# Dequantising rounds moved from GpSimd to VectorE, context values set out in the first part, and new instruction orders

## The chip, the cores and the metric

The kernel runs on one core of one Trainium2 chip. The metric is the device time of one execution in microseconds, as the median of the runs. The engines are TensorE (PE in the profile, with PEld for its weight loads), VectorE (DVE), ScalarE (ACT), GpSimd (POOL) and SyncE (SP), which only issues transfers here.

## The reference, cut to what matters

```
x: 8 x 256 x 256,  ctx: 8 x 64 x 256,  mask: 8 x 64
x = x + attention over ctx (softmax of normalised x against ctx, masked)
x = x + FFN with fp4-quantised weights: gelu(LN(x) @ q(up) + b) @ q(down) + b
# second attention: 16 heads of 128, 4 key/value heads, rope, rms norm
q, k, v = LN(x) @ wq, wk, wv;   k_ctx, v_ctx = ctx @ wk_ctx, wv_ctx
probs = softmax([q.k_ctx, causal q.k] / sqrt(128));  x = x + (probs @ [v_ctx, v]) @ wo
# last FFN, weights quantised in blocks of 64 to 5 bits
for s in 16 shrink factors:   # search: which scale has the least squared error
    scale = max|w| / 15 * s;  deq = clip(round(w / scale), -15, 15) * scale
w' = w + (clip(round(w / best), -15, 15) * best - w)
x = x + relu(LN(x) @ w_fc'.T)**2 @ w_proj'.T
```

## The kernel before

The program is two blocks with a barrier of all engines between them. Most products are made of three bf16 (or fp16) products of high and low parts, to keep float32 accuracy, so for each matrix a "high" copy is made by ACT and a "low" remainder by DVE. Every engine has its own list of calls, written out by hand or by a planner; an engine runs its list in order and each call waits on semaphores for what it needs. The lists are the only thing that sets the order of work.

**The first block (`block_ab`)** does the first attention, the fp4 FFN, the keys and values of the context, the splitting of the weights of the second attention, and half of the search for the shrink factor: `find_round` and `find_square` on ACT, `find_distance` and `find_total` on DVE. The raw weights go through a staging tile `stage_f`; `wc_hi` and `wc_lo` hold the context's split key/value weights, `ctx_hi` and `ctx_lo` the context. `ctx_rest(u)` on DVE makes the low parts `vf_lo` of the context's values; `piece_low(m)` on ACT ends the splitting of weight piece m, of 28.

**The second block (`block_cd`)** begins with the tile `vc`, in which the context's values stand zero-padded to 128 rows, for the two query tiles in different halves: DVE fills 64 rows by 8192 bf16 elements with zeros twice (`memset`, lines 3004 and 3124), and SP copies `vf_hi` and `vf_lo` into the other rows with eight transfers (line 3362). `values(0)` on PE waits for all of that (lines 1899 and 1900). Then a loop of 58 turns runs the second attention, software-pipelined: `project_q`, `squares_q`, `rope_q` (DVE, line 2681), `rotate_q` (POOL), `turn_q`, `score`, `maxima` (DVE), `biases` (POOL), `exps` (ACT), `inverses` and `rests` (DVE), `highs` (ACT), a transposing transfer, `values`, `finish`. Steps are numbered 0 to 63, a step holding two heads.

After step 50 the loop gives way to lists written out call by call, in which the last 14 steps of attention are woven together with the last FFN. For each of eight chunks q of its weights (128 x 512):

1. `deq_unit(q)` on DVE (line 3049) divides by the scale.
2. `deq_round(q)` on POOL rounds and clips, in two instructions (lines 2533 and 2536); the second waits for the first.
3. `deq_scale(q)` on DVE (line 3064) multiplies by the scale.
4. `w_change(q)` on POOL (lines 2541 and 2544) subtracts and adds the raw weight.
5. `w_turn(q)` on PE transposes, `w_high(q)` on ACT and `w_low(q)` on DVE split.

The FFN itself runs over four groups i of four row tiles: `stat(i)` on DVE, `deviation(i)` and `normed(i)` (line 2526) on POOL, `z_turn(i, h)` on PE, `z_high` on ACT, `z_low` on DVE, then for eight k `up(i, k)` on PE (line 1973, six matmuls of 512 columns), `rectify` and `g_high` on ACT, `square` and `g_rest` (line 3114) on DVE, `down(i, k)` on PE (line 1989, twelve matmuls of 256 columns), and `add_ffn(i)` on DVE. `normed(i)` overwrites one tile, so it waits for both `z_turn` of the group before. `down(0, 4)` to `down(0, 7)` wait for the chunk that is made last, q = 7.

POOL's list from the last steps of attention on, before:

```
normed(0) rotate_q(63) biases(60,0) biases(60,1) biases(61,0) deq_round(0) deq_round(1) w_change(0)
biases(61,1) w_change(1) biases(62,0) biases(62,1) deq_round(2) biases(63,0) w_change(2) biases(63,1)
deq_round(3) w_change(3) deq_round(4) deq_round(5) w_change(4) w_change(5) deviation(1) normed(1)
deq_round(6) w_change(6) deq_round(7) w_change(7) deviation(2) normed(2) deviation(3) normed(3)
```

## Time and profile before

| | |
|---|---|
| median of 3 runs | 892.83 us (891.16 to 894.59) |
| profiled execution, its own time | 888.71 us |
| its span, first to last instruction | 886.9 us |
| TensorE clock granted, mean | 0.922 of 2.4 GHz |
| first block | 0 to 255.2 us |
| loop of the second block and its last steps | 255.5 to about 785 us |
| last FFN, woven in from 760 us on | to 883.6 us, then the last store |

Times in the rows are microseconds from the span's start. "Busy" is the time in which an engine works on an instruction; an instruction's duration includes time in which it is held up by another engine at the same memory port, and neighbouring instructions overlap by some 0.08 us.

### The profile page before, as it was taken

How to read it: one execution, taken by the hardware profiler on the slowest of the kernel's cores; microseconds unless marked ns; L12 is line 12 of the kernel's file. 1: busy time of each engine (PE TensorE's matmuls, PEld its weight loads, DVE VectorE, ACT ScalarE, POOL GpSimd, SP SyncE). 2: the span in 40 equal slices, each digit the busy share in tenths (PEclk: the TensorE clock that was granted, in tenths of full speed). 3: DMA queues.
4: the chain of work that ended last, by engine and by line, in shares of the span. 5: the costliest groups of instructions: out<-in, count | busy, mean ns of one | idle time of the engine just before them, and what ended most of it. 6: DMA issues, size and time to landing. Idle time of an engine off the chain costs nothing. (4 is left out here: it accounts for less than half of the span.)

```text
span 886.9 us, 19482 instructions
## 1 busy us (share of the span) xinstructions
PE 723.6 (82%) x5915; PEld 519.3 (59%) x5980; DVE 776.1 (88%) x1794; ACT 715.0 (81%) x2233; POOL 496.6 (56%) x887
## 2 busy tenths in 40 slices
PE   2774796688627799999999999999997977767997
PEld 2333574455314577777777777777775756443765
DVE  4799889888898999999999999999998998645654
ACT  2562799999957999999999999999998966633442
POOL 5632550265438666666666666666657578987300
PEclk9685896899758999999999999999999999988999
DMA  9412000002041454454445445444453344500001
GB/s 252 161 48 95 1 1 1 1 6 91 0 86 19 72 82 82 81 84 86 78 89 84 82 86 78 90 78 87 82 77 75 67 84 107 96 1 1 24 25 48
DMA packets 171559, 59.68 MB, mean 67 GB/s; under 512 B 155584, under 2 KB 169152, under 8 KB 171200
## 3 DMA queue, kind: packets, MB, share of 16 engines
q1 hardware_dynamic: 168528, 55.68, 31.8%
q10 hardware_dynamic: 2928, 2.75, 1.1%
q8 instruction: 49, 0.80, 0.4%
q14 instruction: 54, 0.44, 0.2%
HBM read 16.46 MB, written 2.10 MB: 21 GB/s over the span
## 5 line engine op out<-in xcount | busy, mean ns | idle before, releaser
L2188 ACT ACTIVATE c_p_s<-c_p_s,c_nbias,c_qrms 128x192 f32<-128x192 f32 (+1 forms) x256 | 207.5, 1077 | 7.8 <-POOL c_nbias L2511 7.8
L2201 ACT ACTIVATE c_parts<-c_p_s,c_rinv 128x192 bf16<-128x192 f32 (+1 forms) x256 | 160.3, 1007 | 5.7 <-DVE c_rinv L2728 5.6
L2188 ACT ACTIVATION_READ_ACCUMULATOR c_p_s<-c_p_s,c_nbias,c_qrms 128x1 f32 x256 | 162.4, 742 | 0.0
L112 ACT ACTIVATE off<-off,back 128x512 f32<-128x512 f32 x128 | 128.8, 1033 | 5.1 <-DVE off L105 5.0
L98 ACT ACTIVATE near<-mag,fifteen 128x512 uint8<-128x512 f32 x128 | 127.8, 1023 | 2.2 <-PEq L137 2.2
L2160 ACT ACTIVATE c_junk<-c_p_q 128x128 bf16<-128x128 f32 x256 | 103.0, 837 | 10.6 <-PE c_p_q L1838 10.6
L2737 DVE SCALAR_TENSOR_TENSOR c_parts<-c_p_s,c_rinv,c_parts 128x192 bf16<-128x192 f32 (+1 forms) x256 | 111.2, 479 | 0.1
L2511 POOL TENSOR_TENSOR c_nbias<-c_smax,c_qrms 128x2 f32<-128x2 f32 x128 | 27.9, 218 | 129.2 <-DVE c_smax L2719 128.9
L1887 PE MATMUL c_p_s<-c_kT,c_qT_hi 128*128 128x128 bf16 (+1 forms) x512 | 99.4, 246 | 0.0
L2160 ACT ACTIVATION_READ_ACCUMULATOR c_junk<-c_p_q 128x1 f32 x256 | 96.9, 765 | 0.0
L2719 DVE TENSOR_REDUCE c_smax<-c_p_s 128x1 f32<-128x192 f32 (+1 forms) x256 | 95.9, 418 | 0.5 <-PE c_p_s L1887 0.5
L105 DVE SCALAR_TENSOR_TENSOR off<-mag,near 128x512 f32<-128x512 f32 x128 | 89.5, 709 | 2.9 <-ACT near L98 2.8
L118 DVE TENSOR_REDUCE err<-off 128x8 f32<-128x512 f32 x128 | 84.7, 674 | 3.1 <-ACT off L112 3.0
L2446 POOL TENSOR_TENSOR c_rot<-c_rc,c_rs 128x512 f32<-128x512 f32 x64 | 81.4, 1272 | 2.0 <-DVE c_rs L2686 1.8
L1934 PE MATMUL c_p_y<-wo_hi,vf_hi 128*128 128x256 bf16 x256 | 70.9, 277 | 10.9 <-DVE vf_lo L2755 7.6
L2463 POOL TENSOR_TENSOR c_rms<-c_mean,neghalf 128x5 f32<-128x5 f32 x64 | 76.3, 1192 | 0.5
L2179 ACT CAST c_qT_hi<-c_p_xq 128x512 bf16<-128x512 f32 x64 | 71.5, 1117 | 3.9 <-PE c_p_xq L1867 3.9
L2211 ACT CAST vf_hi<-c_p_o 128x512 bf16<-128x512 f32 x64 | 72.0, 1125 | 2.0 <-PE c_p_o L1916 2.0
L1934 PE MATMUL c_p_y<-wo_lo,vf_hi 128*128 128x256 bf16 x256 | 71.0, 277 | 0.0
L1934 PE MATMUL c_p_y<-wo_hi,vf_lo 128*128 128x256 bf16 x256 | 71.0, 277 | 0.0
L1885 PE MATMUL c_p_s<-kcT_hi,c_qT_hi 128*128 128x64 bf16 x256 | 49.1, 192 | 19.5 <-DVE c_parts L2737 13.3
L1887 PE MATMUL c_p_s<-c_kT,c_qT_lo 128*128 128x128 bf16 (+1 forms) x256 | 63.1, 246 | 0.0
(260 smaller groups left out, 2765.3 us busy)
## 6 DMA issues: line engine op xcount, KB each, us to landing
X<-in_x ACTq DMA_DIRECT2D x4, 512.0 KB, 11.4
a_stage_f<-in_wq SPq DMA_DIRECT2D x1, 2048.0 KB, 7.6
a_stage_f<-in_wo SPq DMA_DIRECT2D x1, 2048.0 KB, 8.2
c_pT<-c_parts SPq DMA_TRANSPOSE x128, 3.3
out<-X SPq DMA_DIRECT2D x8, 256.0 KB, 2.5
a_stage_f<-in_up SPq DMA_DIRECT2D x2, 512.0 KB, 8.8
a_stage_f<-in_down SPq DMA_DIRECT2D x2, 512.0 KB, 12.8
mag<-in_w_fc SPq DMA_DIRECT2D x1, 1024.0 KB, 15.2
```

The costliest lines, as they stand in the source:

```text
L98: self.nc.scalar.activation(self.near(n), self.mag(u), ACT.Relu, bias=self.sb["fifteen"][:, 0:1], scale=-float(INVERSES[self.first + b])). ...
L105: self.nc.vector.scalar_tensor_tensor(self.off(n), self.mag(u), -float(INVERSES[self.first + b]), self.near(n), ALU.mult, ALU.subtract).th ...
L112: self.nc.scalar.activation(self.off(n), self.off(n), ACT.Square, bias=self.sb["back"][:, x:x + 1], scale=float(SHRINKS[x])).then_inc(self ...
L118: self.nc.vector.tensor_reduce(self.sb["err"][:, self.first + b, u * self.CB:(u + 1) * self.CB], self.off(n).rearrange("p (a b) -> p a b", ...
L1887: last = nc.tensor.matmul(own, q[x], k[y], start=False, stop=m == 2, skip_group_check=True)
L1934: last = nc.tensor.matmul(p_y[:, t, :], o[x], w[y], start=j == 0 and i == 0 and t == 0 and n == 0, stop=h == NH - 1 and n == 2, skip_group ...
L2160: last = nc.scalar.activation(junk[:, r], p_q[:, r, :], ACT.Square, accum_out=ssq[:, t, r:r + 1])
L2188: last = nc.scalar.activation(s, s, ACT.Exp, bias=nbias[:, n % 4, t:t + 1], scale=qrms[:, 2 * j + i, t:t + 1], accum_out=rsum[:, n % 4, t: ...
L2201: last = nc.scalar.activation(parts[:, j % 2, i, at], p_s[n % 3][:, at], ACT.Copy, scale=rinv[:, n % 4, t:t + 1])
L2446: nc.gpsimd.tensor_tensor(rot[:, t, 0:REP], rc[:, 0:REP], rs[:, 0:REP], ALU.add).then_inc(q_rotated, 1)
L2719: last = nc.vector.tensor_reduce(smax[:, n % 4, t:t + 1], p_s[n % 3][:, OFF[t]:OFF[t] + ROW[t]], AX, ALU.max, negate=True)
L2737: last = nc.vector.scalar_tensor_tensor(parts[:, j % 2, i, ALL + OFF[t]:ALL + OFF[t] + ROW[t]], p_s[n % 3][:, at], rinv[:, n % 4, t:t + 1] ...
```

## The change

1. **Context values.** `vc` is now allocated for the whole program, and the first block's `stage_f`, `wc_hi`, `wc_lo`, `ctx_hi` and `ctx_lo` are views into it. The two `memset` on DVE and the eight copies at the start of the second block are gone. SP does both at the end of its list in the first block, ten transfers: two from a small tile of zeros (1 MB each, in rows of 512 bytes) and the eight copies. Before them it waits for all weight pieces, all `ctx_rest` and all `readout`.
2. **Rounding.** `deq_round(q)` moves, with the same two operations, from POOL's list to DVE's.
3. **Normalising.** `deviation(i)` makes the negated mean too (one more instruction of 128 x 4), and `normed(i)` adds it where it subtracted the mean before; it is still followed by the multiplication, on POOL.
4. **Orders.** The lists of both blocks are written anew (except for the first calls of each and for the loop). But for `deq_round` each engine has the same calls as before: in the first block 174 on PE, 326 on ACT, 284 on DVE, 58 on POOL. On DVE in the first block, `ctx_rest(3)` to `ctx_rest(7)` stand 25 to 59 places earlier and parts of the search some 20 places later.

```diff
-        stage_f = local("stage_f", [P, 2, 2048], F32)
+        vc = sb["vc"]
+        vc_mem = vc[:].rearrange("p t z b g d -> p (t z b g d)")
+        stage_f = vc_mem[:, 0:8192].bitcast(F32).rearrange("p (a n) -> p a n", a=2)
-        wc_hi = local("wc_hi", [P, DH, NG, 2, HD], BF16)
-        wc_lo = local("wc_lo", [P, DH, NG, 2, HD], BF16)
+        wc_hi, wc_lo = (vc_mem[:, 8192 + i * 2048:10240 + i * 2048].rearrange("p (h g i d) -> p h g i d", h=DH, g=NG, i=2)
+                        for i in range(2))
+        ctx_hi, ctx_lo = (vc_mem[0:T, 12288 + i * 2048:14336 + i * 2048].rearrange("k (b d) -> k b d", b=NB)
+                          for i in range(2))
...
+        zero = local("zero", [P, NG * HD // 2], BF16)
...
             sp.dma_start(stage_o, dr["wo"].rearrange("(k p) n -> p k n", p=P)).then_inc(ld_o, 16)
+            sp.wait_ge(piece_lo, len(PIECES))
+            sp.wait_ge(kv_act, len(UNITS))
+            sp.wait_ge(kv_dve, len(UNITS))
+            sp.wait_ge(read_out, NB)
+            sp.wait_ge(half_set, 2)
+            for half in range(2):
+                sp.dma_start(vc[(1 - half) * T:(2 - half) * T, half].rearrange("k z b (e g) d -> k (z b e) (g d)", e=2),
+                             zero[(1 - half) * T:(2 - half) * T].unsqueeze(1).to_broadcast([T, 4 * NB, NG * HD // 2])
+                             ).then_inc(sb["vc_set"], 16)
+                for z, src in enumerate((vf_hi, vf_lo)):
+                    for odd in range(2):
+                        sp.dma_start(vc[half * T:(half + 1) * T, half, z].rearrange("k (r b) g d -> k b r (g d)", b=2)[:, odd],
+                                     src[odd * T:(odd + 1) * T].rearrange("k r g d -> k r (g d)")
+                                     ).then_inc(sb["vc_ready"], 16)
             sp.wait_ge(ld_tab, 16 * 7)
...
             nc.gpsimd.memset(sb["neghalf"][:], -0.5).then_inc(half_set, 1)
+            nc.gpsimd.memset(zero[:], 0.0).then_inc(half_set, 1)
...
             def deviation(i):
                 pool.wait_ge(norm_stat, 2 * i + 2)
+                nc.gpsimd.tensor_scalar(nmean[:], mv[:, :, 0], -1.0, 1.0, ALU.mult, ALU.mult)
...
-                    last = nc.gpsimd.tensor_scalar(xn[:, t, :], X[:, GT * i + t, :], mv[:, t, 0:1], rstd[:, t:t + 1],
-                                                   ALU.subtract, ALU.mult)
+                    last = nc.gpsimd.tensor_scalar(xn[:, t, :], X[:, GT * i + t, :], nmean[:, t:t + 1], rstd[:, t:t + 1],
+                                                   ALU.add, ALU.mult)
...
-            def deq_round(q):
-                pool.wait_ge(deq_in, q + 1)
-                part(pool, deq_done, q - 1)
-                nc.gpsimd.tensor_scalar(tick[:, q % 2], unit[:, q % 2], MAGIC, MAGIC - QMAX, ALU.add, ALU.max
...
+            def deq_round(q):
+                dve.wait_ge(deq_in, q + 1)
+                part(dve, deq_done, q - 1)
+                nc.vector.tensor_scalar(tick[:, q % 2], unit[:, q % 2], MAGIC, MAGIC - QMAX, ALU.add, ALU.max
+                                        ).then_inc(deq_near, 1)
+                dve.wait_ge(deq_near, 2 * q + 1)
+                nc.vector.tensor_scalar(whole[:, q % 2], tick[:, q % 2], MAGIC + QMAX, -MAGIC, ALU.min, ALU.add
+                                        ).then_inc(deq_near, 1)
...
-            nc.vector.memset(vc[T:P, 0], 0.0).then_inc(vc_set, 1)
-            nc.vector.memset(vc[0:T, 1], 0.0).then_inc(vc_set, 1)
```

(The last two lines stand together here; in the file before they stand at lines 3004 and 3124, each behind the same definitions, of which the change keeps one copy.)

The new lists from the first chunk on, as far as the prediction speaks of them:

```
POOL  normed(0) biases(60,0) rotate_q(63) biases(60,1) biases(61,0) w_change(0) biases(61,1) w_change(1)
      biases(62,0) w_change(2) biases(62,1) biases(63,0) w_change(3) biases(63,1) w_change(4) w_change(5)
      w_change(6) w_change(7) deviation(1) normed(1) deviation(2) normed(2) deviation(3) normed(3)
DVE   deq_unit(0) deq_unit(1) deq_round(0) deq_round(1) deq_scale(0) inverses(60,1) maxima(61,1) ...
      values(62) deq_unit(6) deq_unit(7) deq_round(6) deq_scale(5) deq_scale(6) w_low(2) w_low(3) values(63)
      g_rest(0,0) w_low(4) add(63) g_rest(0,1) g_rest(0,2) w_low(5) deq_round(7) deq_scale(7) g_rest(0,3)
      stat(1) w_low(6) g_rest(0,4) g_rest(0,5) w_low(7) g_rest(0,6) g_rest(0,7) z_low(1,0) stat(2) ...
PE    up(0,3) values(63) finish(62) w_turn(4) finish(63) w_turn(5) up(0,4) down(0,0) w_turn(6) up(0,5)
      down(0,1) up(0,6) up(0,7) w_turn(7) down(0,2) down(0,3) down(0,4) z_turn(1,0) down(0,5) down(0,6)
      z_turn(1,1) down(0,7) up(1,0) up(1,1) z_turn(2,0) up(1,2) up(1,3) z_turn(2,1) up(1,4) ...
```

## Rows read from the trace of the kernel before

**Rows 1.** The page, part 1: busy time of each engine, share of the span, instructions.
```profile
PE 723.6 (82%) x5915; PEld 519.3 (59%) x5980; DVE 776.1 (88%) x1794; ACT 715.0 (81%) x2233; POOL 496.6 (56%) x887
```

**Rows 2.** Windows: the first block, then the loop; busy us (instructions), clock, DMA share, GB/s.
```profile
0.00:255.00 255.00, 168.42 (x981) 108.22 (x988) 216.04 (x433) 193.47 (x416) 107.57 (x191) 0.80 0.18 57
255.00:700.00 445.00, 405.24 (x3820) 306.26 (x3877) 436.12 (x1122) 427.81 (x1583) 284.74 (x597) 0.98 0.47 81
```

**Rows 3.** Windows of the tail; columns PE, PEld, DVE, ACT, POOL, clock, DMA share, GB/s.
```profile
736.00:774.00 38.00, 28.97 (x248) 20.80 (x247) 27.05 (x59) 26.20 (x68) 32.94 (x25) 1.00 0.49 98
774.00:782.00 8.00, 1.10 (x8) 0.65 (x7) 4.17 (x5) 0.00 (x0) 7.84 (x5) 0.83 0.00 1
...
829.00:883.00 54.00, 53.23 (x386) 37.83 (x386) 31.44 (x49) 23.08 (x40) 0.00 (x0) 1.00 0.06 21
sum 147.00, PE 120.15 PEld 82.58 DVE 88.07 ACT 67.28 POOL 78.02; mean PE 30.04 PEld 20.65 DVE 22.02 ACT 16.82 POOL 19.51
```

**Rows 4.** POOL's groups from 736 to 830: busy us, mean ns, idle before.
```profile
L2533 POOL TENSOR_SCALAR mag<-mag 128x512 f32<-128x512 f32 x8 | 17.1, 2139 | 2.4 <-DVE mag L3049 1.9
L2526 POOL TENSOR_SCALAR wkv_hi<-X,c_d_mv,c_d_rstd 128x256 f32<-128x256 f32 x12 | 17.0, 1427 | 0.3
L2536 POOL TENSOR_SCALAR mag<-mag 128x512 f32<-128x512 f32 x8 | 15.4, 1930 | 0.7
L2544 POOL TENSOR_TENSOR err<-xT_hi,off 128x512 f32<-128x512 f32 x4 | 6.0, 1511 | 0.3
...
L2541 POOL TENSOR_TENSOR off<-mag,xT_lo 128x512 f32<-128x512 f32 x4 | 5.4, 1360 | 3.1 <-DVE mag L3064 3.1
```

**Rows 5.** Waits of DVE and PE in the tail: us in total, times, longest.
```profile
DVE mag L3064 <- POOL mag L2536: 23.8, 8, 6.4
...
PE c_p_y L1934 <- DVE vf_lo L2755: 7.1, 2, 6.9
```

**Rows 6.** Timeline at the second block's start: start, us, instruction, idle before it.
```profile
259.24 0.22 ACT L2160 ACTIVATION_READ_ACCUMULATOR c_junk<-c_p_q 128x1 f32 x1
...
260.20 4.69 POOL L2454 TENSOR_SCALAR c_mean<-c_ssq 128x5 f32<-128x5 f32 x1 [13.18 <-ACT c_v_hi L2171]
...
260.81 3.47 DVE L3124 MEMSET c_vc<- 64x4096 uint32 x1 [0.91 <-issue]
...
264.75 0.67 DVE L2681 TENSOR_TENSOR c_rc<-c_p_q,cosw 128x512 f32<-128x512 f32 x1
...
266.17 0.59 PE L1838 MATMUL c_p_q<-wq_hi,xT_hi 128*128 128x512 bf16 x1 [6.61 <-DVE c_rs L2686]
```

**Rows 7.** SP's issues of the copies into vc, first and last, and their landing.
```profile
255.52 1.37 SPq L3362 DMA_DIRECT2D c_vc<-vf_hi  x2
...
260.69 1.71 SPq L3362 DMA_DIRECT2D c_vc<-vf_lo  x2
...
DMA to landing us min/median/max: 3.3/5.2/6.6
```

**Rows 8.** DVE groups from 690 on, of one float32 operand and of two.
```profile
L3015 DVE TENSOR_TENSOR off<-err,best 128x1024 f32<-128x1024 f32 x1 | 1.2, 1206 | 0.0
...
L3020 DVE TENSOR_SCALAR off<-off 128x1024 f32<-128x1024 f32 x1 | 0.7, 675 | 0.0
```

**Rows 9.** DVE groups from 736 to 806 that ran beside POOL's work.
```profile
L3064 DVE TENSOR_TENSOR mag<-mag,near 128x512 f32<-128x512 f32 x8 | 7.6, 956 | 23.8 <-POOL mag L2536 23.8
...
L3049 DVE TENSOR_TENSOR mag<-xT_lo,near 128x512 f32<-128x512 f32 x4 | 4.0, 990 | 0.0
```

**Rows 10.** Windows: from the first deq_unit to the last deq_scale.
```profile
736.40:806.00 69.60, 50.48 (x373) 34.10 (x372) 42.17 (x83) 36.08 (x84) 60.02 (x42) 0.95 0.27 54
```

**Rows 11.** Windows of PE's up (line 1973), then of its down (line 1989) alone.
```profile
829.00:882.30 53.30, 23.48 (x102) 9.97 (x102) 1.00 0.06 21
...
829.00:882.30 53.30, 31.77 (x276) 27.01 (x276) 1.00 0.06 21
```

**Rows 12.** The first block's normalising on POOL: ns min/median/max, first and last start.
```profile
L1159 POOL TENSOR_SCALAR a_xn<-X,a_nmean,a_rstd x32: 552/558/1133, 71.8 to 241.7; 128x256 f32<-128x256 f32 x32
```

More of the change, by code:

```diff
@@ L2997, in add_ffn @@
-            def add_ffn(i):
-                dve.wait_ge(down_out, FK * (i + 1))
-                for s in range(2):
-                    here = X[:, GT * i + 2 * s:GT * i + 2 * s + 2, :]
-                    last = nc.vector.tensor_tensor(here, p_d[s][:], here, ALU.add)
-                last.then_inc(d_added, 1)
-            nc.vector.memset(vc[T:P, 0], 0.0).then_inc(vc_set, 1)
-            trials = [P, NSHRINK, NBLK]
-            cand = flat(sb["off"], None)[:, 0:NSHRINK * NBLK].rearrange("p (i k) -> p i k", i=NSHRINK)
@@ L3117, in add_ffn @@
-            def add_ffn(i):
-                dve.wait_ge(down_out, FK * (i + 1))
-                for s in range(2):
-                    here = X[:, GT * i + 2 * s:GT * i + 2 * s + 2, :]
-                    last = nc.vector.tensor_tensor(here, p_d[s][:], here, ALU.add)
-                last.then_inc(d_added, 1)
-            nc.vector.memset(vc[0:T, 1], 0.0).then_inc(vc_set, 1)
             for s in range(FIRST, CUT):
@@ L3190, in _ @@
+            find_total(62)
+            maxima(56, 0)
+            find_total(63)
+            maxima(56, 1)
+            maxima(57, 0)
+            inverses(56, 0)
+            choose_least()
+            choose_equal()
+            rests(56, 0)
+            inverses(56, 1)
+            turn_q(58)
+            rope_q(61)
+            rests(56, 1)
+            turn_q(59)
+            maxima(57, 1)
+            inverses(57, 0)
+            values(55)
             maxima(58, 0)
-            find_distance(62)
@@ L3219, in _ @@
+            inverses(59, 0)
+            rope_k(63)
+            add(55)
             rests(58, 1)
@@ L3234, in _ @@
-            turn_q(63)
-            inverses(60, 0)
+            deq_unit(1)
+            deq_round(0)
+            deq_round(1)
+            deq_scale(0)
             inverses(60, 1)
-            deq_unit(1)
-            deq_scale(0)
-            rests(60, 0)
-            rests(60, 1)
-            values(59)
-            z_low(0, 0)
             maxima(61, 1)
             inverses(61, 0)
+            values(59)
+            rests(60, 1)
+            rests(61, 0)
+            turn_q(62)
             deq_scale(1)
-            rests(61, 0)
@@ L3247, in _ @@
-            z_low(0, 1)
+            z_low(0, 0)
             inverses(61, 1)
-            maxima(62, 0)
-            maxima(62, 1)
+            turn_q(63)
             w_low(0)
             rests(61, 1)
+            maxima(62, 0)
+            deq_unit(2)
+            deq_round(2)
+            deq_scale(2)
+            maxima(62, 1)
+            maxima(63, 0)
             inverses(62, 0)
-            deq_unit(2)
             values(60)
+            z_low(0, 1)
             rests(62, 0)
-            maxima(63, 0)
+            deq_unit(3)
@@ L3270, in _ @@
+            deq_round(5)
             rests(63, 1)
-            w_low(2)
-            deq_unit(5)
-            values(62)
-            g_rest(0, 0)
-            deq_scale(4)
-            deq_scale(5)
+            w_low(1)
+            values(62)
+            deq_unit(6)
+            deq_unit(7)
+            deq_round(6)
+            deq_scale(5)
+            deq_scale(6)
+            w_low(2)
             w_low(3)
             values(63)
+            g_rest(0, 0)
+            w_low(4)
+            add(63)
@@ L3279, in _ @@
             g_rest(0, 1)
-            add(63)
-            stat(1)
-            w_low(4)
-            deq_unit(6)
             g_rest(0, 2)
             w_low(5)
+            deq_round(7)
+            deq_scale(7)
             g_rest(0, 3)
-            deq_scale(6)
+            stat(1)
+            w_low(6)
+            g_rest(0, 4)
+            g_rest(0, 5)
+            w_low(7)
+            g_rest(0, 6)
+            g_rest(0, 7)
             z_low(1, 0)
-            deq_unit(7)
+            stat(2)
```

1548 lines of the change are left out of this document (656 added, 892 removed).

## Prediction

> **What bounds the kernel now.** I read the page's busy times first. No engine is busy all the time, VectorE (DVE) most with 88%, TensorE (PE) with 82% [rows 1]. Such averages hide stages, so the windows come next. In the loop DVE is busy for 436.1 of 445 us and ScalarE (ACT) for 427.8: there, nothing is to be had but by taking work from both. In the first block DVE has 216.0 of 255 and ACT 193.5 [rows 2]. Then the tail, in which the last steps of attention are woven with the last FFN: between 736 and 774 GpSimd (POOL) is busy for 32.9 of 38 us while DVE is busy for 27.1 and PE for 29.0; between 774 and 782 POOL has 7.8 of 8 us and PE 1.1; only from 829 on is PE dense, 53.2 of 54 us. Over these 147 us PE works 120.2 and is idle for 26.9 [rows 3]. That is where time can be won.
>
> What POOL does there is in its groups: the two roundings of a chunk take 2.14 and 1.93 us, sixteen of them 32.5 us, more than all of `w_change` (1.36 and 1.51 us for the dearer forms), and the twelve instructions of `normed` 17.0 us at 1.43 [rows 4]. The waits say who pays: DVE waited 23.8 us in eight waits for the second rounding. As DVE takes its list in order, that wait holds `values` and `rests` of attention behind it too, and PE waited 7.1 us for the low part of an attention output, although attention needs nothing of the dequantising [rows 5]. So in the tail POOL is the bound, through DVE's order. The chain from the first chunk (736.4) runs on POOL to the last `normed`, and from 829 on PE.
>
> **The two fillings with zeros and the copies.** At the second block's start DVE fills until 264.28 before its first rope can run at 264.75, though ACT had the squares that it waits for at 259.46; PE's second projection waits 6.61 us for that rope, and POOL's first small instruction takes 4.69 us beside the second filling [rows 6]. Without the fillings the rope starts at about 259.5, 5.25 us earlier, and everything after it is bound by chains that start there and by a loop without slack, so I carry 5.25 us through to the end. Bounds: nothing, if the pipeline's filling is bound by something else, and 6.9 us, DVE's two fillings of 3.47.
>
> What is added: ten issues on SP at the end of the first block. Eight issues took 6.9 us, from 255.52 to 262.40 [rows 7], or 0.86 each, so ten take 8.6 us, and the barrier waits for SP. They start when the last weight piece is split. Behind that `piece_low(27)` stand 31 calls in ACT's new list; at ACT's mean of 0.47 us an instruction in this block (193.47 over 416) [rows 2] that is 14.4 us at least, which hides the 8.6. Without that cover they would cost 8.6 us. The copies landed 5.2 us after their issue [rows 7]; `values(0)` comes only after about eight turns of the loop, so also 2 MB of zeros are in time. POOL's extra zeroing of 256 elements stands at the very start, where POOL waits for loads. The move costs 0.
>
> **Rounding on DVE.** The trace has no such instruction on DVE of 128x512. The nearest is one of one float32 operand and two operations on 128x1024, 0.675 us, where two operands take 1.206 [rows 8]; two operands at half the width take 0.67, as the first rope does [rows 6], so half the width costs 0.56 of the whole: 0.375 us. But a DVE instruction that comes while POOL works may be held up. `deq_scale` took 0.956 us and `deq_unit` 0.990 in the mean beside POOL [rows 9], 0.29 and 0.32 over 0.67. I take 0.375 + 0.29 = 0.665 us, sixteen times: 10.6 us. Bounds: 6.0 us without any holding, 15.3 at 0.956 each.
>
> The Trainium skill's page "SBUF — State Buffer", section "SBUF: two separate sides", speaks against this edit: VectorE and GpSimd share a pair of ports that is locked for a whole instruction by an instruction in a two-port mode or with two SBUF operands, and the other one blocks fully. The 4.69 us of POOL beside the filling [rows 6] agree with it; that DVE's instructions beside a POOL busy for nine tenths lose only 0.29 us in the mean says that its full price is not paid here, since they mostly start just when POOL's own instruction, for which they waited, has ended. With the roundings on DVE that no longer holds, which is rival D below.
>
> Now the sum on DVE. From the first `deq_unit` to the last `deq_scale` it was busy for 42.2 us in 69.6 [rows 10]. In the new order five calls of one wide instruction (`values(58)`, `z_low(1,0)`, `z_low(1,1)`, `g_rest(0,3)`, `g_rest(0,4)`) and `stat(1)` fall outside that stretch: 5 x 0.96, and 1.0 as my estimate for the eight short ones. That leaves 36.4, and with 10.6 for roundings 47.0 us. If DVE has no gaps the last `deq_scale` ends at 736.4 + 47.0 = 783.4 instead of 806.0. POOL has for this stretch only `w_change` (eight times 2.9, 23 us) and six tiny biases, so DVE is the bound there.
>
> **From the last chunk to the end.** `w_change(7)` adds 2.9: 786.3. Behind `w_turn(7)` PE's new list has 24 `up`, 30 `down` and 6 `z_turn`. In the dense end PE did 17 `up` (102 matmuls by 6) and 23 `down` (276 by 12) and two `z_turn` in 53.3 us [rows 11]; a `z_turn` estimated at 0.5 leaves 1.31 us for a step. So 54 x 1.31 = 70.7, with seven turns of 0.5, 74.2 us: PE ends at 860.5. From PE's end (882.3) to the span's end is 4.6 us, unchanged: 865.1. Less 5.25 of the start: 859.9, or 27.0 below the span of 886.9.
>
> Before `w_turn(7)` PE is no bound: it worked 66.9 us between 736 and 829 (120.15 less 53.23) [rows 3], much of it now placed behind.
>
> **Normalising.** The same instruction with add and multiply takes 0.56 us in the first block [rows 12], against 1.43 here [rows 4]. It is not in the sum, but it keeps the sum: after `w_change(7)` at 786.3 POOL must do `deviation(1)` and `normed(1)`. By my estimate of 1.8 us for the three short instructions and 4 x 0.56, `z_turn(1,0)` could start at 790.4; PE has `w_turn(7)` and three `down` till 790.7. At 1.43 us each it would be 793.8, 3 us late, and much the same for group 2. So this edit hides about 6 us that would otherwise come back as a wait.
>
> **The orders.** Apart from the roundings each engine has the same calls. I cost the new orders at nothing, within 4 us either way: in the first block DVE's 39 idle us [rows 2] could shrink or grow, and no row says which.
>
> **The sum against the runs.** The span of 886.9 lies in an execution of 888.71 us, the median of the runs is 892.83. I take the difference over to the median: 892.8 - 27.0 = 865.8 us.
>
> **Rivals.**
> A, the forecast, 865.8, with its own range of 860 to 872: 0.57.
> B, **PE becomes the only bound**: the 26.9 idle us of the tail all go, and 5.25 at the start: 892.8 - 32.1 = 860.7, and some us lower where the clock of 0.83 between 774 and 782 [rows 3] also recovers. For it: DVE's rest waits no more. Against it: PE can't do `down(0,2)` and all behind it before the last chunk. 0.12.
> C, **the lists wait on each other**: the dense 47.0 us of DVE are not reached, since its calls wait for ACT's and PE's halves of attention. DVE had 71% of 736 to 774 [rows 3] and 98% in the loop [rows 2]; at 80% the stretch is 58.8 us, 11.8 more: 877.6. 0.14.
> D, **the port**: each of the 32 dequantising instructions on DVE meets one of POOL and waits for it. POOL's sixteen of `w_change` hold it for at most 23 us, of which 9.3 (32 x 0.29) are counted: 13.7 more, 879.5. For it the 4.69 us [rows 6], against it the means [rows 9]. 0.10. (This is what the Trainium skill's page on SBUF, same section, would have.)
> E, **slower**: SP holds the barrier. If each of the ten issues waited for the landing of the one before, they would take 52 us, 37.6 more than the cover: 903. It decides from 41 us for the ten on. For it: the transfers of zeros have 2048 rows each, a form that the trace doesn't show. Against it: the eight issues overlapped with their landings [rows 7]. 0.04.
> The rest, 0.03, is a change that does nothing.
>
> **How the numbers follow.** The likeliest is A, 865.8. Low end: B with 4 us for the clock and a little more, 856. High end: A with no gain at the start (5.25), roundings at 0.956 (4.7) and 3 us of waits of DVE, 879, which also holds C and half of D. Outside lie E, the rest, and parts of B and D, under 0.15. Faster by more than 0.5%, which is about what this kernel's measurement can tell from no change, are A to D: 0.93; within it 0.03; slower 0.04.
>
> **What would show it.** Right: the first rope of the second block starts 4 to 5 us after its barrier and not 9; the rounding on DVE has a mean of 0.6 to 0.7 us; DVE's wait for POOL (23.8 us) is gone; the last `deq_scale` comes 47 to 52 us after the first `deq_unit`; PE is dense from `w_turn(7)` on, about 74 us; `normed` has a mean near 0.6. Wrong: a gap on all engines at the end of the first block while SP issues (E); DVE instructions of 1.3 us and more beside `w_change` (D); DVE idle for more than 5 us in that stretch, behind ACT or PE (C); or a first block that ends more than 4 us off 255.2, for which I have no term.

## The result, and the profile after

The changed kernel takes 855.62 us (median of 4 runs, 854.78 to 856.24) against 892.0 beside it: a ratio of 0.959, with an interval of 0.9562 to 0.9618. That is faster, as forecast, but by 36.4 us where 27.0 were forecast; 855.6 lies just below the range of 856 to 879. The profiled execution has a span of 853.2 us and a time of its own of 855.05. Against the span of before that is 33.7 us less.

The page's busy times, which answer to [rows 1]:

```profile
span 853.2 us, 19486 instructions
PE 710.3 (83%) x5912; PEld 515.1 (60%) x5980; DVE 771.1 (90%) x1808; ACT 715.5 (84%) x2233; POOL 448.7 (53%) x876
```

The start of the second block, which answers to [rows 6]: PE's and DVE's first instructions of it, and POOL's.

```profile
250.71 0.63 PE L1858 MATMUL c_p_q<-wq_lo,xT_hi 128*128 128x512 bf16 x1 [20.78 <-PEq L137]
254.25 0.69 DVE L2685 TENSOR_TENSOR c_rc<-c_p_q,cosw 128x512 f32<-128x512 f32 x1 [2.51 <-ACT c_junk L2180]
258.36 0.69 DVE L2685 TENSOR_TENSOR c_rc<-c_p_q,cosw 128x512 f32<-128x512 f32 x1 [0.40 <-ACT c_junk L2180]
254.72 0.20 POOL L2474 TENSOR_SCALAR c_mean<-c_ssq 128x5 f32<-128x5 f32 x1 [29.14 <-ACT c_v_hi L2191]
```

PE begins at 250.71, where it began at 255.93 (in both traces the record of its very first product is missing): the first block is 5.2 us shorter, which no term of the sum had. Then the first rope comes 3.5 us behind PE's start and not 8.8, and POOL's small instruction takes 0.20 us where it took 4.69. The second rope came at 270.10 before and at 258.36 now. From the third on, each of the loop's ropes is 11.3 us earlier than before, through the whole loop (the 57th at 653.40 for 664.71). So 5.2 us are the first block, 6.1 the start, and the loop itself neither wins nor loses.

Two windows, from the first rope of the block to the second, before and after (columns: window, its length, then the busy time of PE, PEld, DVE, ACT and POOL with the number of instructions, the granted clock, the share of the DMA engines, GB/s):

```profile
264.75:270.10 5.35, 3.93 (x13) 2.00 (x14) 3.19 (x8) 2.48 (x10) 4.30 (x7) 0.50 0.50 84
254.25:258.36 4.11, 2.55 (x16) 1.57 (x16) 3.71 (x8) 2.79 (x15) 3.47 (x4) 1.00 0.00 0
```

In both, PE starts the second projection 0.15 us behind the end of the rope's second multiplication. Before, PE had been idle for 6.61 us by then [rows 6] and the granted clock stayed at 0.50, the lower level of 1.2 GHz; now it had been idle for 1.76 us and the clock is 1.00, that is 2.4 GHz. So the second rope follows the first after 4.11 us, not 5.35.

SP's ten issues at the end of the first block (start, duration, tile and source), which answer to [rows 7]:

```profile
229.55 0.72 SPq L352 DMA_DIRECT2D vc<-a_zero  x1
230.31 5.57 SPq L357 DMA_DIRECT2D vc<-vf_hi  x2
235.92 3.48 SPq L357 DMA_DIRECT2D vc<-vf_lo  x2
239.44 0.62 SPq L352 DMA_DIRECT2D vc<-a_zero  x1
240.11 6.72 SPq L357 DMA_DIRECT2D vc<-vf_hi  x2
246.87 2.05 SPq L357 DMA_DIRECT2D vc<-vf_lo  x2
```

They last 19.4 us, more than twice my 8.6, and end 1.1 us before DVE's last work of the block (249.99).

The windows of the tail, from the first `deq_unit` to the end of the last `deq_scale`, and from there to PE's end; they answer to [rows 3, 10], with the same columns.

```profile
728.60:769.40 40.80, 33.45 (x283) 24.42 (x281) 39.21 (x84) 27.32 (x68) 19.84 (x19) 1.00 0.42 91
769.40:848.60 79.20, 78.45 (x560) 54.74 (x557) 49.31 (x92) 37.93 (x66) 18.24 (x23) 1.00 0.06 21
```

The stretch that took 69.6 us takes 40.8. DVE is dense in it (39.2 us), POOL half idle. Behind it PE is idle for 0.75 us in 79.2. From the first `deq_unit` to PE's end PE was idle for 26 us before (119.7 busy of 145.8 between 736.4 and 882.2) and is idle for 8.1 now. Its busy time fell as well, from 119.7 to 111.9 us with ten records fewer, and the granted clock over this part rose from 0.95 to 1.00; no run changes the clock alone, so its share of the 7.8 us is not shown.

The dequantising groups and POOL's, over 725 to 800, which answer to [rows 4, 9]:

```profile
L2829 DVE TENSOR_TENSOR mag<-mag,near 128x512 f32<-128x512 f32 x8 | 5.4, 688 | 0.1
L2823 DVE TENSOR_SCALAR mag<-mag 128x512 f32<-128x512 f32 x8 | 4.4, 546 | 0.3
L2820 DVE TENSOR_SCALAR mag<-mag 128x512 f32<-128x512 f32 x8 | 3.4, 420 | 0.1
L2814 DVE TENSOR_TENSOR mag<-xT_lo,near 128x512 f32<-128x512 f32 x4 | 2.6, 680 | 0.0
L2553 POOL TENSOR_TENSOR off<-mag,xT_hi 128x512 f32<-128x512 f32 x4 | 5.6, 1393 | 12.0 <-DVE mag L2829 12.0
```

DVE rounds in 0.42 and 0.55 us what took POOL 2.14 and 1.93. Its wait for POOL, 23.8 us in [rows 5], is gone, and POOL waits for DVE instead: 19.9 us in seven waits. That is idle time of an engine that is not the bound.

One piece of the timeline, DVE and then POOL:

```profile
737.74 0.68 DVE L2837 TENSOR_TENSOR wq_hi<-c_p_q,wq_hi 128x512 bf16<-128x512 f32 x1
...
754.08 1.38 DVE L2823 TENSOR_SCALAR mag<-mag 128x512 f32<-128x512 f32 x1
```

```profile
737.63 1.27 POOL L2556 TENSOR_TENSOR err<-xT_hi,off 128x512 f32<-128x512 f32 x1
...
753.79 1.39 POOL L2553 TENSOR_TENSOR off<-mag,xT_hi 128x512 f32<-128x512 f32 x1 [3.13 <-DVE mag L2829]
```

Both DVE instructions lie beside one of POOL. The first reads PSUM (`c_p_q`) and is not held; the second goes from SBUF to SBUF and lasts until 0.28 us behind POOL's end. It is the only one of the 32 dequantising instructions that was held.

### The profile page after: what moved, and what is told of

The parts are those of the page before. It is cut to its first block and busy times, and to the rows that moved or that the text cites. A ratio compares the mean times of both kernels' runs of the same rounds, so it can differ in the third digit from the quotient of the medians.

```text
span 853.2 us, 19486 instructions
## 1 busy us (share of the span) xinstructions
PE 710.3 (83%) x5912; PEld 515.1 (60%) x5980; DVE 771.1 (90%) x1808; ACT 715.5 (84%) x2233; POOL 448.7 (53%) x876
## 5 line engine op out<-in xcount | busy, mean ns | idle before, releaser
L2531 POOL TENSOR_TENSOR c_nbias<-c_smax,c_qrms 128x2 f32<-128x2 f32 x128 | 26.0, 203 | 132.9 <-DVE c_smax L2723 132.5
L1858 PE MATMUL c_p_q<-wq_lo,xT_hi 128*128 128x512 bf16 x127 | 49.1, 387 | 25.9 <-PEq L137 20.8
L1905 PE MATMUL c_p_s<-kcT_hi,c_qT_hi 128*128 128x64 bf16 x256 | 49.3, 192 | 23.8 <-DVE c_parts L2741 15.3
## 6 DMA issues: line engine op xcount, KB each, us to landing
X<-in_x ACTq DMA_DIRECT2D x4, 512.0 KB, 11.4
```

## The experiments

Fourteen kernels. The times in the traces are told by marks: the end of DVE's last work in the first block (249.99 in the changed kernel), the 57th rope (653.4), the first `deq_unit` (728.6), the end of the last `deq_scale` (769.4), PE's end (848.6), the span's end (853.2).

**1. The changed kernel again.** 

> The changed kernel itself once more, beside the three others of this group, since kernels that have the same lists for the end of the program differed there by 2 to 3 us in the first group, with a granted clock of 1.00, 0.96 and 0.93 in the stretch from 730 to 770. If that is the chip's clock and not the edits, this run too may lie up to 3 us off 855.6.

Measured: 856.39 us (855.34 to 857.11; before 888.97, ratio 0.9617, 0.9575 to 0.966). The first block ends 0.8 us later than in the first trace; from the 57th rope on each mark is within 0.4 us of it, and the granted clock of the stretch is 1.00 again. As far as one more trace can say, the 2 to 3 us are not chance of this kernel.

**2. Values put in place at the second block's start.**

```diff
 # block_ab, SP: the two transfers of zeros and the eight copies removed
+            nc.vector.memset(vc[T:P, 0], 0.0).then_inc(sb["vc_set"], 1)   # block_cd, DVE
+            nc.vector.memset(vc[0:T, 1], 0.0).then_inc(sb["vc_set"], 1)
 # block_cd, SP: the eight copies of before
```

> The changed kernel, but the context's zero-padded values are put in place at the start of the second block again: two fillings on VectorE and eight copies, as before the change; the first block's new order, the roundings on VectorE and the new last lists stay. In the traces of before and after every rope of the loop came 11.3 us earlier, where I had forecast 5.25. Theory 1 (two separate gains: about 6.1 us from the start of the second block, about 5.2 us from the first block's new order): the first block still ends at about 250, the first rope comes 9 us after the barrier instead of 4, and the time is 6 us above the changed kernel, some 861.7 us. Theory 2 (the first block became shorter because of this edit, not because of its order): the first block ends at 255 again and the time is 11 us up, 867. Theory 3 (pipeline filling hides the fillings with zeros): less than 2 us.

Measured: 865.18 us (864.09 to 865.58; ratio 0.9707, 0.9682 to 0.9732), 9.6 us above the changed kernel. Of the span's 10.6 us, 1.8 come before the end of the first block (251.8), 6.0 between it and the loop, 2.8 behind the loop. The middle part is theory 1; the other two neither theory had. The first block doesn't go back to 255, so theory 2 falls, and theory 3 too.

**3. The first block's old lists.**

```diff
 # block_ab: the written-out lists of PE, ACT, POOL and DVE as before the change
```

> The changed kernel with the first block's four lists of before (174, 326, 58 and 284 calls in the old order); all else is as changed, so SyncE still issues the ten transfers at the end of the first block. In the old order the last part of the context's values is made at 245.1, and the ten issues took 19.4 us in the trace of after (229.6 to 248.9), not the 8.6 I had forecast. Theory 1 (the order gave 5.2 us, and the issues need 19.4 us of cover, which only the new order gives): SyncE holds the barrier until about 264.6, all other engines idle from 255 on, and the time is about 14 us above the changed kernel, 870. Theory 2 (the order gave 5.2 us, the issues are short when nothing else uses the queues): barrier at 255.3, 861. Theory 3 (the order gave nothing): no difference.

Measured: 874.65 us (870.83 to 875.44; ratio 0.9809, 0.9779 to 0.9839). Theory 1, and dearer in the median than the 870 it gave (the profiled execution has 870.83, the lowest of the four). SP's issues, and two windows (columns as above):

```profile
245.25 0.72 SPq L352 DMA_DIRECT2D vc<-a_zero  x1
246.01 5.53 SPq L357 DMA_DIRECT2D vc<-vf_hi  x2
...
262.43 2.17 SPq L357 DMA_DIRECT2D vc<-vf_lo  x2
```

```profile
255.00:260.00 5.00, 0.00 (x0) 0.00 (x0) 0.19 (x1) 0.00 (x0) 0.00 (x0) 0.50 1.14 212
260.00:265.00 5.00, 0.00 (x0) 0.00 (x0) 0.00 (x0) 0.00 (x0) 0.00 (x0) 0.50 1.16 212
```

The windows show all engines at rest for 10 us but for the 0.19 us in which DVE ends its work, while SP issues until 264.6. The issues are as long as in the changed kernel; only the cover is gone. This is my rival E's mechanism, at the price that it had not: without the new first lists the edit costs 5 us more than it brings (874.65 here, 869.49 in the next kernel, which leaves it out).

**4. Both at once.**

```diff
 # the edits of 2 and of 3
```

> Both of the other two edits at once: the first block's lists of before, and the zero-padded values put in place at the start of the second block, so that all up to the end of the loop is as before the change; only the roundings, the normalising and the last lists are new. Theory 1: the first rope is at 264.7 again and the time is 11.3 us above the changed kernel, about 867, less than with the old lists alone, since no transfers hold the barrier. It leaves 25 us of the whole gain to the last part. Rival (an interaction: the old first block and the old start give more or less than their sum, for example because SyncE's copies collide with other transfers): more than 2 us off 867.

Measured: 869.49 us (868.74 to 870.32; ratio 0.976, 0.9738 to 0.9782). The loop is 11.4 us later, within 0.1 us of the kernel before; 2.6 us more come behind the loop. The time is 4.3 us above experiment 2: that is the new order of the first block, in a program without the transfers.

**5. Copies first.** Two kernels, one with the old first lists and one with the new.

```diff
             for half in range(2):
-                sp.dma_start(vc[...], zero[...])      # 1 MB of zeros
                 for z, src in enumerate((vf_hi, vf_lo)):
                     ...                               # four copies
+            for half in range(2):
+                sp.dma_start(vc[...], zero[...])
```

> The kernel of first_old (the changed kernel with the first block's lists of before, 874.65 us, barrier held by SyncE until 264.7) with SyncE's ten issues in another order: the eight copies first, the two transfers of zeros last. In first_old a copy issued behind a transfer of zeros took 1.1 to 3.3 us to issue, where the kernel before had 0.7 to 1.0. Theory 1 (an issue is slow because the queue is still full of the rows of zeros, 2048 each): the ten issues take 7 to 9 us, from 245.2 to about 254, under VectorE's last work, so the barrier falls at 255.3 and the time is 9 us below first_old, 865. It would be what I had forecast for the issues (8.6 us). Theory 2 (an issue costs what its own rows cost, wherever it stands): no difference.

Measured: 865.58 us (864.11 to 866.84; ratio 0.9725, 0.9688 to 0.9762), 9.1 below experiment 3; the two profiled executions differ by 4.8 only.

```profile
245.19 1.37 SPq L354 DMA_DIRECT2D vc<-vf_hi  x2
246.60 1.96 SPq L354 DMA_DIRECT2D vc<-vf_lo  x2
...
252.12 5.82 SPq L358 DMA_DIRECT2D vc<-a_zero  x2
```

The eight copies issue in 6.9 us again, as in [rows 7], and the second transfer of zeros is now the slow one: the pair takes 5.8 us where each took 0.7 behind copies. So what stands right behind a transfer of 2048 short rows is slow to issue, which speaks for theory 1 (that the queue is still full is argued, no row shows it); but the ten take 12.8 us and not 7 to 9, SP still holds the barrier until 257.9, and by the marks 6.7 us of the gain are there. That the time came out at 865 is partly luck.

> The changed kernel with the same other order of SyncE's ten issues, copies first. There they run from 229.6 to 248.9, and the other engines end at 250.0. Theory 1 (all of it is hidden, so a shorter one gives nothing): within 1.5 us of 856. Rival (the barrier or the start waits for the transfers after all): 2 us or more below.

Measured: 856.38 us (854.08 to 858.84; ratio 0.9624): theory 1, the issues are hidden in the changed kernel whatever they cost.

**6. The first block's new order alone**, put into the kernel before.

```diff
 # before.py, block_ab: the written-out lists of PE, ACT, POOL and DVE as after the change
```

> The kernel before with one edit: the first block's four lists are those of the changed kernel; the zero-padded values, roundings, normalising and last lists are as before. Theory 1 (the order alone shortens the first block): it ends at 250 to 251.5 instead of 255.2 and the time is 4 to 5 us below the kernel before. Theory 2 (the shorter first block came with the transfers or with the shared memory of the staging tiles): within 1.5 us of the kernel before.

Measured: 888.78 us (884.21 to 889.33) against 892.35: 3.6 less, ratio 0.9948, 0.9926 to 0.997. The first block ends at 251.7 and the loop is 3.5 us earlier. Theory 1 in kind, a little less than it said. In this one trace the 3.5 us are lost again behind the last `w_change` (77.3 us to PE's end for 73.6), so the gain in time rests on the medians of 8 and 13 runs. The first block's end is at 255.2 to 256.3 in the four kernels with old lists and no transfers there, at 251.7 and 251.8 in the two with new lists and no transfers, and at 249.0 to 251.5 in the eight with both, 250.4 in the mean. Each of the two pairs that differ in the order alone shows 3.5 us (this kernel and the one before, experiments 2 and 4). The last 1 to 2 us would go with the move of the values, but the eight kernels with the same first block differ among themselves by 2.5, and with the old lists the transfers bring nearly nothing (255.2 and 255.1 in experiments 3 and 5): that part is not settled.

The waits say what the order removed. DVE's waits in the first block of the kernel before:

```profile
DVE kcT_lo L1308 <- ACT kcT_hi L713: 4.8, 3, 2.5
DVE err L118 <- ACT off L112: 3.0, 5, 1.1
DVE off L105 <- ACT near L98: 2.8, 7, 0.7
```

and in experiment 6 (the search's waits are no longer among the largest, down to 1.1 us):

```profile
DVE xT_lo L1328 <- ACT xT_hi L724: 3.4, 2, 2.5
DVE a_kraw L1299 <- ACT vf_hi L708: 2.7, 2, 2.4
DVE kcT_lo L1308 <- ACT kcT_hi L713: 1.7, 3, 1.0
```

Each wait for ACT in the search was short, but there were twelve; ACT's parts now stand further ahead of DVE's. Not all waits shrank: that for `xT_hi` was 0.4 us before.

**7. Roundings back on GpSimd.**

```diff
-            def deq_round(q): ... nc.vector.tensor_scalar(...)      # in DVE's list
+            def deq_round(q): ... nc.gpsimd.tensor_scalar(...)      # in POOL's list, ahead of w_change
```

> The changed kernel with the two rounding instructions of each chunk on GpSimd again (on its list right ahead of what follows them), all else and the order of VectorE's other calls as changed. Theory 1 (GpSimd is then the bound of that stretch: eight times 2.6 us of w_change and eight times 4.07 us of roundings, some 55 us with the biases, where the changed kernel needs 40.8): the last deq_scale comes 53 to 58 us after the first deq_unit, and the time is 12 to 17 us above the changed kernel, about 870. Rival 1 (the new lists, not the engine, gave it): less than 5 us. Rival 2 (the stretch is as long as before the change, 69.6 us, as GpSimd and VectorE wait for each other in turn): 28 us, 884.

Measured: 877.75 us (877.27 to 878.39; ratio 0.9859), 21.4 above experiment 1, between theory 1 and rival 2. The stretch takes 64.3 us, of which POOL is busy for 53.8, as theory 1 had it; in the other 10.5 POOL is idle, for 8.5 us in waits for DVE, which in its turn waits for POOL for 20.8 us in seven waits. The granted clock in the stretch is 0.79, where the changed kernel has 1.00, and 282 products keep PE busy for 43.4 us and not 33.5; what that adds was not separated.

```profile
727.60:791.90 64.30, 43.35 (x282) 29.82 (x280) 36.19 (x68) 27.53 (x67) 53.80 (x35) 0.79 0.26 58
```

**8. Roundings on VectorE alone**, put into the kernel before.

```diff
+            def deq_round(q): ... nc.vector.tensor_scalar(...)      # DVE: right ahead of deq_scale(q)
-            def deq_round(q): ... nc.gpsimd.tensor_scalar(...)
```

> The kernel before, with one edit: deq_round is on VectorE, each call right ahead of its deq_scale. Lists, start and normalising (subtract and multiply, 1.43 us) are as before. In the group before this one, roundings back on GpSimd cost the changed kernel 21 to 23 us, and the last lists of before cost it nothing. Theory 1 (the move alone is nearly the whole gain of the tail): 20 to 23 us below the kernel before, some 868. Rival 1 (without the add form of the normalising, which was worth 9 us to the changed kernel, the move gives less): 12 to 16 us. Rival 2 (old lists and old engine belong together): less than 8 us.

Measured: 875.12 us (873.92 to 877.08) against 890.56: 15.4 less, ratio 0.9836, 0.9798 to 0.9875. That is rival 1. The stretch takes 55.9 us, and PE is idle for 15 us from its start on.

**9. The last lists of before**, with roundings on DVE right ahead of `deq_scale`.

```diff
 # block_cd: the written-out lists of PE, ACT, POOL and DVE as before the change
```

> The changed kernel with the second block's written-out lists of before on all four engines; each deq_round stands on VectorE right ahead of its deq_scale. First block, start and loop as changed, roundings on VectorE, normalising by add and multiply. Theory 1 (the new lists matter as much as the engine: VectorE had 42.2 us of work from the first deq_unit to the last deq_scale in the old order, and 7 us of roundings come to it, where the new order has 40.8 in all; and GpSimd's normed(1) stands ahead of w_change(6) and (7) there): the stretch takes 49 to 56 us, the time is 8 to 15 us above the changed kernel, 864 to 871. Rival (the move alone gives all of it): within 3 us of the changed kernel.

Measured: 855.53 us (855.14 to 857.31; ratio 0.9613), 0.9 below experiment 1: that is the rival. What theory 1 said of the stretch holds, and still it says nothing of the time:

```profile
725.40:779.20 53.80, 46.10 (x347) 32.50 (x348) 46.72 (x98) 34.40 (x83) 24.29 (x26) 0.94 0.34 70
779.20:850.80 71.60, 68.85 (x493) 48.05 (x490) 44.89 (x80) 31.43 (x56) 13.73 (x16) 1.00 0.07 23
```

The last `deq_scale` ends 9.8 us later than in the changed kernel, but the first `deq_unit` comes 3.2 us earlier, PE has done 347 matmuls by then and not 283, and its idle time from the first `deq_unit` on is 10.5 us in all, against 8.1. The new last lists only trade the one for the other.

**10. Roundings doubled.**

```diff
+                for n in range(2):      # twice more, the same result
+                    nc.vector.tensor_scalar(tick[:, q % 2], unit[:, q % 2], MAGIC, MAGIC - QMAX, ALU.add, ALU.max)
                 nc.vector.tensor_scalar(tick[:, q % 2], unit[:, q % 2], MAGIC, MAGIC - QMAX, ALU.add, ALU.max
```

> The changed kernel with two more copies of the first rounding instruction per chunk on VectorE, sixteen in all, each with a wait for the one before (the result is the same). They take about 0.45 us each by the trace of after (0.42 and the gap), 7.2 us in all. Theory 1 (VectorE is the bound from the first deq_unit to the last deq_scale, and TensorE's dense 76 us start behind it): the stretch grows from 40.8 to 48 us and the time by 6 to 8 us, some 862.5. Rival 1 (TensorE is the bound by now, with enough other work to fill with): less than 3 us. Rival 2 (more collisions at the port with GpSimd's w_change): more than 10 us.

Measured: 865.36 us (863.9 to 866.46; ratio 0.9717), 9.0 above experiment 1. The sixteen took 7.7 us. The stretch grew from 40.8 to 50.2. Nearly theory 1, with a share of rival 2: one of the added and one of the old were held beside `w_change`, by some 0.95 us each. In this order of the lists DVE is the bound there, with more than its own price; the granted clock in the stretch is 0.90 for 1.00.

**11. Collisions.** Two of every four dequantising calls moved next to POOL's `w_change`.

```diff
             deq_scale(0)
+            deq_round(1)
+            deq_scale(1)
...          # and so for deq_unit(3), deq_round(3), deq_scale(3) behind deq_scale(2), and deq_round(5), deq_scale(5) behind deq_scale(4)
```

> The changed kernel, in which for the pairs of chunks (0, 1), (2, 3) and (4, 5) the roundings and the scaling of the second follow at once behind the scaling of the first, when GpSimd begins w_change of the first; nothing else moves. Theory 1 (an instruction of VectorE with all operands in SBUF that meets one of GpSimd waits until that one ends, here up to 1.27 us, and the changed kernel has few such meetings only since its lists seldom put the two side by side): 5 to 7 of the 24 instructions of these chunks take 0.8 to 1.4 us more than 0.43 or 0.69, the stretch of 40.8 us grows by 3 to 6, the time too. Theory 2 (0.3 us for each instruction beside a busy GpSimd, my forecast): the means stay within 0.1 us of after's (0.42, 0.55, 0.69), the time within 1.5 us.

Measured: 868.31 us (867.38 to 869.27; ratio 0.9758), 11.9 above experiment 1. DVE, then POOL, in the first pair:

```profile
731.81 0.42 DVE L2820 TENSOR_SCALAR mag<-mag 128x512 f32<-128x512 f32 x1
732.26 1.37 DVE L2823 TENSOR_SCALAR mag<-mag 128x512 f32<-128x512 f32 x1
733.67 1.63 DVE L2829 TENSOR_TENSOR mag<-mag,near 128x512 f32<-128x512 f32 x1
```

```profile
731.97 1.38 POOL L2553 TENSOR_TENSOR off<-mag,xT_hi 128x512 f32<-128x512 f32 x1 [3.31 <-DVE mag L2829]
733.43 1.32 POOL L2556 TENSOR_TENSOR err<-xT_hi,off 128x512 f32<-128x512 f32 x1
```

The rounding that began at 732.26 ended at 733.63, 0.28 us behind POOL's end at 733.35; the scaling that began at 733.67 ended 0.55 behind POOL's at 734.75. Six of the 24 instructions were held so, by 0.94 to 0.96 us each, and one of chunk 6 by 1.06. So theory 1 holds for the instructions. The stretch, 54.3 us, grew by 13.5 though, and the holding is only 5.8 us more than the changed kernel has (1 of 32 held); the other 7.7 are idle time of DVE, 9.4 us for 1.6. Attention's calls now stand behind these, which the expectation had left out, and the granted clock in the stretch is 0.81 for 1.00, so that the same 283 products keep PE busy for 40.9 us and not 33.5. Which of the two makes DVE wait was not separated.

**12. Normalising.** Two kernels: the old form in the changed kernel, the new one in the kernel before.

```diff
-                    last = nc.gpsimd.tensor_scalar(xn[:, t, :], X[:, GT * i + t, :], nmean[:, t:t + 1], rstd[:, t:t + 1],
-                                                   ALU.add, ALU.mult)
+                    last = nc.gpsimd.tensor_scalar(xn[:, t, :], X[:, GT * i + t, :], mv[:, t, 0:1], rstd[:, t:t + 1],
+                                                   ALU.subtract, ALU.mult)
```

> The changed kernel, but GpSimd's normalising subtracts the mean and multiplies again (128x256 at 1.2 to 1.4 us as before, instead of 0.56), without the negated mean. My forecast: this edit hides about 6 us that would come back, 3 us each in groups 1 and 2, so 861.6. Rival (TensorE has other work ahead of the transposes of the normalised rows, and in the changed kernel it waits for GpSimd for only about 2 us in all): less than 2 us, 855 to 857.

Measured: 864.72 us (863.8 to 867.16; ratio 0.971, 0.9685 to 0.9735), 9.1 above the changed kernel. Up to the last `w_change` the marks are 2.9 us later (0.8 of it in the first block), as in other kernels; from there to PE's end 6.7 more. That is my forecast, and here is the wait:

```profile
PE c_p_kv L1978 <- POOL wkv_hi L2546: 5.2, 3, 2.4
```

> The kernel before with one edit: GpSimd's normalising adds the negated mean and multiplies (0.56 us for 128x256 instead of 1.43). GpSimd is the bound of the last part there, with normed(1) ahead of the last two chunks, so 4 x 0.87 = 3.5 us of its work go from the path. Theory 1 (only that, since TensorE waits for the chunks and not for normed(2) and (3)): 3 to 4 us below the kernel before. Theory 2 (the last two groups give as much again): 6 us or more. Theory 3 (the gain exists only once the roundings are off GpSimd): less than 1 us.

Measured: 884.35 us (883.78 to 885.92) against 892.35: 8.0 less, ratio 0.9912, 0.9889 to 0.9934. Theory 2 by the medians; the two profiled executions differ by 3.8 us, as theory 1 has it, and that of before is one of the shorter ones of its kernel (888.71). The edit stands alone; whether 4 or 8 us are its own is not settled by the traces.

## Why the prediction was wrong, step by step

In the span the forecast was 6.7 us short, 33.7 for 27.0: 5.2 in the first block, 0.8 to 0.9 at the start of the second and 0.65 behind the loop.

**The orders** is the step that failed: "I cost the new orders at nothing, within 4 us either way". In the first block they were worth 3.6 us alone (experiment 6), 4.3 with experiment 2's start, and the block ended 5.2 us earlier with all edits together. I had DVE's 39 idle us there in [rows 2] and priced no part of them, though the waits that I had not asked for say where they lie. The low end of the range, 856, is rival B less 4 us for the clock "and a little more": the ±4 of the orders is not in it. In the tail the same step was right: the new lists there gave nothing (experiment 9).

**The two fillings and the copies** was right in mechanism: the first rope came 5.3 us nearer to the block's end, for 5.25. It missed what PE's wait does to the clock: without the 6.61 us of idle time the second projection runs at a granted clock of 1.00 and not 0.50, and the second step takes 4.11 us for 5.35 (the windows above). The third rope gives 0.4 of these 1.2 us back, so 6.1 us reach the loop (6.0 by experiment 2). The issues of SP were mis-sized, 19.4 us for 8.6, and hidden nevertheless; but the 14.4 us of cover that I counted would not have been enough. It was 20.4, and a property of the new first lists. With the old ones SP ends 9.4 us behind the rest (experiment 3), so "the move costs 0" rests on another edit, which the prediction did not say.

**Rounding on DVE** was mis-sized at 0.665 us; it is 0.42 and 0.55, 7.8 us in all for 10.6. The 0.29 of holding was a mean over a rule that knows no mean. Before, two of eight `deq_scale` took 1.75 us and the other six 0.69: held were those that began just behind an instruction of POOL, until its end. DVE's busy time in the stretch was 39.2 us for 47.0: 2.8 of that are the roundings and 4.4 the `deq_unit` and `deq_scale`, which the sum took over as they were held before (0.94 to 0.99 and 0.956 us) and which now take 0.68 to 0.69. The Trainium skill's page "SBUF — State Buffer", section "SBUF: two separate sides", says that between GpSimd and a VectorE instruction in a two-port mode or with two SBUF inputs, whichever starts first has the shared ports for its whole instruction; the traces agree (experiment 11: such instructions of DVE end 0.28 to 0.55 us behind POOL's that began first). The 4.69 us of [rows 6], which the prediction counts as agreement, are a weaker case: a filling has no SBUF input, and POOL's row there begins 0.61 us ahead of the filling's and ends 0.61 us behind it, so the rows don't say who began first. Rival D took that rule and let each of 32 meet an instruction of POOL. One did (the timeline above). POOL starts `w_change` when `deq_scale` ends, and then the new list gives DVE work that reads PSUM, which runs at its usual 0.68 us beside POOL. So the question was not whether the ports lock but what stands next to what.

**From the last chunk to the end.** The stretch took 40.8 us and not 47.0 (−6.2); the first `deq_unit` came 75.2 us behind the 57th rope instead of 71.7 (+3.5), as the new lists have it (71.6 with the old ones, experiment 9); from the last `w_change` to PE's end there were 76.1 us for 74.2 (+1.9), and `w_change` took 3.1 for 2.9. The sum, 22.4 us, is 0.65 from the 21.75 forecast, and not because each term was right. Experiment 9 shows why it was safe: DVE's stretch may end 10 us later if PE has something else to do. That PE bounds the whole of it now is argued from its 8.1 idle us, not shown; in experiment 10, with the same lists as the changed kernel, more work of DVE still costs time.

**Normalising** was right in mechanism: "This edit hides about 6 us". It is 6.7 by the trace of experiment 12 and 9.1 by the medians.

**The sum against the runs.** The other 3.5 of the 10.2 us between 865.8 and 855.6 come from the executions and not from the kernel. The profiled execution of before lies 4.1 us below the median that was shown, which I carried over; that of after lies 0.6 below its own.

Of the rivals, B (PE the only bound) is there in part: of PE's 26 idle us 18 went, and the clock that it spoke of recovered, with 7.8 us of busy time. C, D and E did not happen; E's mechanism is real and was 1.1 us away.

Alone, in the kernel before, the roundings give 15.4 us, the normalising 8.0 and the first order 3.6; taken out of the changed kernel, the values' place costs 9.6. These make 36.6 of the measured 36.4, though not all are independent (the roundings cost 21.4 when taken out) and each holds some us that no trace explains, so that the sum comes out so well is partly luck. What stays open is 1 to 2 us of the first block and 2 to 3 us behind the loop that differ between kernels with the same lists there. Of the latter, 1.1 to 1.4 go with the granted clock: DVE's stretch takes 40.8 to 41.0 us in the four with a clock of 1.00 in it and 42.0 to 42.2 in the four with 0.96. The rest lies between the 57th rope and the first `deq_unit` (75.2 to 77.6 us).

## What to carry to other kernels

A transfer, or a small instruction, that costs nothing because something covers it has its price in that cover: ask how long the cover is, which edit supplies it, and what the issues cost behind each other, not one by one. When a change brings a new order of a stretch that has idle time, that idle time is a term with a size, and its many short waits are worth asking for. Where two engines lock each other out, count meetings, one by one from the list, and don't spread a mean over the instructions. When an edit ends a long wait of PE, read the granted clock behind that wait too: the work there may speed up as well.

## What the runs showed of the hardware

SP's issue of a copy took 0.6 to 1.1 us behind other copies. In the changed kernel, with a transfer of 2048 rows of 512 bytes ahead of every four, it took 0.6 to 4.3 us, and 3.1 and 4.3 right behind such a transfer. That transfer itself took 0.6 to 0.8 us, and 4.9 to 5.0 when it stood behind another of its kind.

PE's second projection, behind 6.61 us of idle time, ran at a granted clock of 0.50, behind 1.76 us at 1.00; the products of 512 columns followed each other after 0.43 and 0.21 us.

An instruction of GpSimd on 128x5 that takes 0.20 us took 4.69 to 4.93 beside VectorE's filling of 64x4096 (in six kernels). In experiment 5, with the DMA engines as busy (a share of 1.24) but no filling, it took 0.20.

GpSimd does 128x256 as add and multiply in 0.56 us (0.80 to 0.84 in the mean beside VectorE) and as subtract and multiply, with operands of the same size, in 1.22 at least (1.39 to 1.55 in the mean). VectorE rounds 128x512 float32 with two operations from SBUF to SBUF in 0.42 us, GpSimd in 1.93; VectorE takes 0.69 us for two such operands. Seven of its 32 dequantising instructions were held in experiment 11, by 0.94 to 1.06 us each, and each of the seven had met an instruction of GpSimd that had begun 0.24 to 0.56 us earlier.
